# The value products of one half of each head group moved behind the last sigmoid, and image writes spread over the first stage

### Which function is being tuned?

```python
x = x + 0.5 * ffn(layernorm(x))          # ffn: tanh(h @ W1 @ W2 @ W3 + bias)
x = x + attn(layernorm(x))
x = x + 0.5 * ffn(layernorm(x))

def attn(x):                              # 16 heads of 8 features
    q, k, v = (x @ W.T + b as [row, head, token, 8] for Wq, Wk, Wv)
    sim = (q @ k.T) / sqrt(8) / (abs(temperature) + 0.1)
    scores = 0
    for fi, freq in enumerate([31, 37, 41, 43, 47]):
        scores += alpha[head, fi] * sin(2 * pi * sim / freq + phi[head, fi])
    w = sigmoid(scores)
    w = w / (sum(w, axis=-1) + 1e-10)
    out = (w @ v) joined over heads @ Wo.T + bo
    return layernorm(out) * gamma + beta
```

### What was edited?

The second quad's 16 value products are issued right behind the first quad's, when the last sigmoid is done, ahead of the first angle sets that wait for sines. The first quad's are issued in four groups, each waiting for one sigmoid more. Value products of hT, key and query projections are issued in single matmuls at neighbouring angle sets, the projections in column halves. On the DMA queue, SyncE's loop of stage A is unrolled, and the first images are written from step 10 on in parts, with the second part behind the first pairs' loads. In stage A the normalisation of x1 moves from ScalarE to VectorE, and GpSimd leaves out its shift.

```diff
+            def first_images(row, turn, j):
+
+                if row == IMAGES_FROM:
+                    write_queries(0, 0)
+                if row == IMAGES_FROM + 1:
+                    write_keys(0, 0)
+                if row == IMAGES_FROM + 2:
+                    write_keys(0, 1)
+                if row == IMAGES_FROM + 3:
                     sp.wait_ge(b_cst, IMAGE_CONSTS * 16)
                     sp.wait_ge(s_ones, 5)
                     load_pair(0, 0)
+                if row == IMAGES_FROM + 4:
                     load_pair(0, 1)
-
+                    write_image(0, 1)
+
+            IMAGES_FROM = 10
             pipelined(sp, ((0, load_x), (0, load_rest), (0, store_image_constants), (4, store_x1), (6, store_hT),
-                           (6, first_hT), (4, first_pairs)))
+                           (6, first_hT), (0, first_images)), peeled=B // NS)
...
+            def project(bank, n, part, done):
+
+                cols = slice(part * L // 2, (part + 1) * L // 2)
+                mm = nc.tensor.matmul(ps[:, bank, cols], wqk[:, n, :], hT[:, cols], start=True, stop=True)
+                if part == 1:
+                    mm.then_inc(done, 1)
...
+            def values(bank, half, t):
+
+                mm = nc.tensor.matmul(ps[:, bank, VH * t:VH * (t + 1)], hT[:, P * t:P * (t + 1)],
+                                      wvT[:, VH * half:VH * (half + 1)], start=True, stop=True)
+                if t == TC - 1:
+                    mm.then_inc(b_vps, 1)
...
-            PIECES = tuple(set_of(m * BLOCKS) for m in (2, 4, 5, 7))
-            VALUES_AT, KEYS_AT, QUERIES_AT = (set_of(m * BLOCKS) for m in (19, 27, 32))
+            EARLY = TC
+            PIECES_FROM = SETS
+            PIECES = [(t, g) for t in range(EARLY, TC) for g in range(G)]
+            VALUES_FROM, KEYS_FROM, QUERIES_FROM = (set_of(m * BLOCKS) for m in (18, 27, 32))
...
                     if end:
-                        pe.wait_ge(b_o, b * NQ + 1 + COPY_CREDIT)
+                        pe.wait_ge(b_o, b * NQ + 2 + COPY_CREDIT)
                     for t in range(TC):
+                        pe.wait_ge(b_sig, b * UNITS_ROW + half * UNITS + G + t)
                         attend(b, QPH * half, t)
+                    if half == 0 and not last:
+                        pe.wait_ge(b_xq, b + 2)
+                    elif not end:
+                        pe.wait_ge(b_v, n_half + 2)
+                    pe.wait_ge(b_sig, b * UNITS_ROW + (half + 1) * UNITS)
+                    for t in range(TC if end else EARLY):
+                        attend(b, QPH * half + 1, t)
...
-                            (4, normalise(hn, lambda j: x1t[j], 1, a_n2)),
...
+            def normalise_x1(row, turn, j):
+                dve.wait_ge(m_rstd[1], row + 1)
+                for t in range(TC):
+                    last = nc.vector.tensor_scalar(hn[j][:, t, :], x1t[j][:, t, :], mv[:, j, 1, t, 0:1], rstd[:, j, 1, t:t + 1],
+                                                   ALU.subtract, ALU.mult)
+                last.then_inc(a_n2, 1)
```

More of the change, by code:

```diff
@@ L254, in pipelined @@
                         work(step - lag, (step - lag) // NS, (step - lag) % NS)
[L255 to L258, removed]
+            if peeled < B // NS:
+                with eng.Fori(peeled, B // NS) as i:
+                    for j in range(NS):
+                        for lag, work in stages:
+                            work(i * NS + (j - lag), i + (j - lag) // NS, (j - lag) % NS)
             for step in range(B, B + max(lag for lag, _ in stages)):
@@ L387, in first_hT, with write_queries @@
                     sp.dma_start(hT[:, :], hT_d[0]).then_inc(b_h, 16)
-            def write_image(n, part):
+            def write_queries(n, part):
                 heads = slice(part * H // 2, (part + 1) * H // 2)
@@ L398, in write_image, with write_keys @@
                     sp.dma_start(q_d[heads, HD * at:HD * (at + 1)].rearrange("h r f l -> h r (f l)"), src).then_inc(b_img[part], 16)
+            def write_keys(part, c):
+                heads = slice(part * H // 2, (part + 1) * H // 2)
+                rows_p = slice(part * P // 2, (part + 1) * P // 2)
+                for at, n_k in ((0, 2 * c), (1, 2 * c), (2, 2 * c + 1)):
+                    sp.dma_start(k_d[heads, c, HD * at:HD * (at + 1), :],
+                                 k_sp[rows_p, n_k, :].bitcast(F32)).then_inc(b_img[part], 16)
+            def write_image(n, part):
+                write_queries(n, part)
                 for c in range(2):
-                    for at, n_k in ((0, 2 * c), (1, 2 * c), (2, 2 * c + 1)):
-                        sp.dma_start(k_d[heads, c, HD * at:HD * (at + 1), :],
-                                     k_sp[rows_p, n_k, :].bitcast(F32)).then_inc(b_img[part], 16)
+                    write_keys(part, c)
             def load_pair(n, pair):
@@ L582, in spread_tables, with transposes @@
                                  start=True, stop=True).then_inc(s_wps, 1)
-            def transposes(src, bank, ready, done):
+            def transposes(src, bank, ready, done, copied=None):
                 def work(row, turn, j):
                     pe.wait_ge(ready, row + 1)
+                    if copied and not (isinstance(row, int) and row < 2):
+                        pe.wait_ge(copied, row - 1)
                     for t in range(TC):
@@ L607, in feed_forward, with project_keys, project_queries @@
                 return work
[L609 to L623, removed]
+            def project(bank, n, part, done):
[3 more added lines that the diff above has]
+                    mm.then_inc(done, 1)
+            def project_keys(b, part):
+                if part == 0:
+                    pe.wait_ge(b_h, (b + 1) * 16)
+                project(BK_B, 1, part, b_kps)
+            def project_queries(part):
+                project(BK_A, 0, part, b_qps)
+            def values(bank, half, t):
[3 more added lines that the diff above has]
+                    mm.then_inc(b_vps, 1)
             def first_projections(row, turn, j):
@@ L628, in first_projections @@
                     pe.wait_ge(s_tables, 1)
-                    project_keys(0)
-                    project_queries(0)
-                    values(V_FIRST, 0)
+                    for part in range(2):
+                        project_keys(0, part)
+                    for part in range(2):
+                        project_queries(part)
+                    for t in range(TC):
+                        values(V_FIRST, 0, t)
             pipelined(pe, ((2, feed_forward(A_FF, a_c1, a_ff)),
@@ L636, in _ @@
                            (1, spread_tables),
-                           (4, transposes(hn, A_TR, a_n2, a_t2)),
+                           (4, transposes(hn, A_TR, a_n2, a_t2, a_c2)),
                            (0, first_projections)), peeled=2)
@@ L655, in angle_set, with attend @@
                 mm.then_inc(b_t, 1)
-            def attend(b, q, t):
+            def attend(b, q, t, heads=range(G)):
                 bank = (BK_B, BK_A)[q % QPH]
-                if t == 0:
-                    pe.wait_ge(b_sig, b * UNITS_ROW + G * (q + 1))
-                for g in range(G):
+                for g in heads:
                     mm = nc.tensor.matmul(ps[R * g:R * (g + 1), bank, :], v_s[:, t, q * G + g, :],
@@ L665, in attend @@
                                           start=(t == 0), stop=(t == TC - 1))
-                if t == TC - 1:
-                    mm.then_inc(b_pv, 1)
-            PIECES = tuple(set_of(m * BLOCKS) for m in (2, 4, 5, 7))
-            VALUES_AT, KEYS_AT, QUERIES_AT = (set_of(m * BLOCKS) for m in (19, 27, 32))
+                    if t == TC - 1 and g == G - 1:
+                        mm.then_inc(b_pv, 1)
+            EARLY = TC
+            PIECES_FROM = SETS
+            PIECES = [(t, g) for t in range(EARLY, TC) for g in range(G)]
+            VALUES_FROM, KEYS_FROM, QUERIES_FROM = (set_of(m * BLOCKS) for m in (18, 27, 32))
             def row(b, first, last):
@@ L680, in row @@
                         angle_set(b, half, s)
-                        if s == PIECES[0]:
+                        if s == PIECES_FROM:
                             pe.wait_ge(b_v, n_half + 1)
[L684 to L698, removed]
+                        if PIECES_FROM <= s < PIECES_FROM + len(PIECES) and not (first and half == 0):
+                            t, g = PIECES[s - PIECES_FROM]
+                            attend(pb, pq, t, (g,))
+                        if VALUES_FROM <= s < VALUES_FROM + TC and not end:
+                            if s == VALUES_FROM:
+                                if first and half == 0:
+                                    pe.wait_ge(b_xq, 1)
+                                else:
+                                    pe.wait_ge(b_o, n_half * QPH + COPY_CREDIT)
+                            values(BK_A, nh, s - VALUES_FROM)
+                        if half == 0 and not last:
```

(13 more changed lines are left out.)

### What did one profiled run look like?

How to read it: one execution, slowest core, us unless ns; L and a number is a source line. 1 busy time by engine, 2 the same in 40 slices (tenths; PEclk the granted TensorE clock), 3 DMA queues, 4 the chain that set the end, 5 groups by cost and what they waited for, 6 DMA issues and landing times.

```text
span 3265.8 us, 31415 instructions
## 1 busy us (share of the span) xinstructions
PE 2207.8 (68%) x8129; PEld 1094.0 (33%) x8129; DVE 2669.8 (82%) x2158; ACT 3032.3 (93%) x2390; POOL 109.9 (3%) x153
## 2 busy tenths in 40 slices
PE   5467766666676666666676666677666666667658
PEld 4333333333333332333333333333333233333236
DVE  5298787878888787879878787888878787987767
ACT  5599999999999999999999999999999999999966
POOL 3100000000000000000000000000000000000025
PEclk8699998898999889889988988899988988998975
DMA  3535343434434343343534343443434434353233
GB/s 117 177 82 141 69 108 96 101 94 102 126 76 122 75 109 97 96 113 82 142 68 106 97 100 92 102 126 74 122 77 107 100 96 113 82 139 68 60 103 107
DMA packets 95399, 331.67 MB, mean 102 GB/s; under 512 B 24059, under 2 KB 25090, under 8 KB 72706
## 3 DMA queue, kind: packets, MB, share of 16 engines
q1 hardware_dynamic: 95362, 331.24, 40.6%
HBM read 223.42 MB, written 107.74 MB: 101 GB/s over the span
## 4 chain that ended last, share of the span: by engine, by line
ACT 57%; issue 16%; PE 13%; DVE 9%; SPq 2%; ACTq 1%; DMA 1%; POOL 0%; DVEq 0%; POOLq 0%
ACT sins L822 42%; ACT acc L829 11%; DVE acc L1032 8%; PE ps L653 8%; PE ps L663 3%; ACT L829 1%; ACT L822 1%; ACT acc L781 1%; PE ps L621 1%; SPq L401 1%; ACTq L820 1%; PE ps L589 1%; PE ps L604 0%; DVE sins L910 0%; PE ps L727 0%
## 5 line engine op out<-in xcount | busy, mean ns | idle before, releaser
L822 ACT ACTIVATE sins<-ps 128x1536 f32<-128x1536 f32 (+1 forms) x1728 | 2317.9, 1501 | 95.2 <-PE ps L653 94.4
L653 PE MATMUL ps<-qt,kt 128*128 128x512 f32 x5120 | 1683.3, 442 | 748.9 <-ACT sins L822 685.6
L1032 DVE SCALAR_TENSOR_TENSOR acc<-acc,ratio,sins 128x2048 f32<-128x2048 f32 x768 | 1748.1, 2343 | 0.0
L653 PEld LDWEIGHTS ps<-qt,kt 128*128 128x128 f32 x5120 | 867.3, 195 | 1629.3 <-ACT sins L822 1437.7
L1032 DVE SCALAR_TENSOR_TENSOR acc<-sins,ratio 128x2048 f32<-128x2048 f32 x256 | 592.7, 2346 | 380.5 <-ACT sins L822 380.4
L663 PE MATMUL ps<-acc,v_s 128*32 128x512 f32 x2048 | 345.2, 797 | 231.1 <-ACT acc L829 231.1
L829 ACT ACTIVATE acc<-acc,alpha_s 128x2048 f32<-128x2048 f32 x256 | 488.0, 1989 | 0.4
L663 PEld LDWEIGHTS ps<-acc,v_s 128*32 128x32 f32 x2048 | 62.4, 135 | 416.5 <-ACT acc L829 231.0
L1041 DVE COPY o_sb<-ps 128x512 f32<-128x512 f32 x64 | 43.8, 685 | 137.6 <-PE ps L663 137.6
L759 POOL TENSOR_TENSOR acc<-acc,gb_bc 128x512 f32<-128x512 f32 x16 | 20.7, 1295 | 3038.5 <-DMA acc<-x_scratch 3038.1
L781 ACT ACTIVATE acc<-acc,sins 128x128 f32<-128x128 f32 x192 | 77.6, 484 | 31.5 <-POOL sins L750 31.3
(11 more groups left out here) (93 smaller groups left out, 517.8 us busy)
## 6 DMA issues: line engine op xcount, KB each, us to landing
qt<-q_image SPq DMA_DIRECT2D x512, 320.0 KB, 5.8
q_image<-q_hi SPq DMA_DIRECT2D x64, 640.0 KB
kt<-k_image SPq DMA_DIRECT2D x256, 128.0 KB, 6.8
k_image<-k_sp SPq DMA_DIRECT2D x192, 128.0 KB
q_image<-q_lo SPq DMA_DIRECT2D x32, 640.0 KB
acc<-in_L_attn_x SPq DMA_DIRECT2D x16, 256.0 KB, 2.8
x_scratch<-acc SPq DMA_DIRECT2D x16, 256.0 KB, 3.0
hT_scratch<-acc SPq DMA_DIRECT2D x16, 256.0 KB, 3.2
```

The lines of the kernel that those rows point to most:

```text
L653: mm = nc.tensor.matmul(ps[:, (s % SETS) * BANKS_SET + i, :], kt[:, slot, a, P * kb:P * (kb + 1)], qt[:, slot, f, :], start=True, stop=True)
L822: act.activation(ring[:, at:at + hi - lo, :], ps[:, bank:bank + hi - lo, :], ACT.Sin, scale=-TWO_PI_DOWN).then_inc(b_sin, 1)
L1032: ins = nc.vector.scalar_tensor_tensor(out=acc[:, unit, :], in0=before, scalar=ratio[:, h, f - 1:f], in1=sins[:, m % SINS, :], op0=ALU.mul ...
```

### How fast was the old version?

| | |
|---|---|
| median of 3 runs | 3267.54 us (3265.74 to 3270.12) |
| profiled execution | 3267.58 us, span 3265.8 us |
| ScalarE (ACT) busy | 3032.3 us, 93% |
| VectorE (DVE) busy | 2669.8 us, 82% |
| TensorE (PE) busy | 2207.8 us, 68% |
| GpSimd (POOL) busy | 109.9 us, 3% |
| chain that ended last | ACT 57%, issue 16%, PE 13%, DVE 9% |

### Faster or slower?

Run time went down by 2.6%.

| | before | after |
|---|---|---|
| median of 4 runs | 3266.84 us | 3181.10 us (3179.81 to 3181.53) |
| span of the profiled execution | 3265.8 us | 3179.3 us |

The ratio is 0.9737 with a 95% interval of 0.9723 to 0.9752: 2.6% faster.

What follows compares the result with a forecast made beforehand. The prediction took ScalarE to bound the kernel's middle, idling before its sines for TensorE's angles. From 3267.5 us it took 53 for the passages and 16 for the start, giving 3198 us, range 3168 to 3228.

Steps and rivals of the forecast that it cites:

- the mechanism: Attention-stage passages between half rows: second quad follows the first at full clock, so ScalarE idles less before its sines.
- the sum: Whole kernel: 3267.5 us less 53 for the passages and 16 for the start, giving 3198 us.
- The term of the passages: 31 passages between half rows: one wait of about 1.3 us replaces 3.0, saving 53 us.
- One wait of about 1.3 us: Each passage: ScalarE has work until 1648.6, its next angles are ready near 1649.9.
- Projections and values in single matmuls: Attention stage: single matmuls move almost nothing, as no wait stands there.
- The term of the start: Stage A: spread image writes let the first sine come near 140 rather than 155.8, saving 16 us.
- The way to a slower kernel: Passages: TensorE stays at half clock, second quad takes 6.6 us, start gains nothing, time 3308 us; slower had chance 0.04.
- one reason of the forecast: Passages: full clock is kept up because TensorE hardly pauses, so the second quad takes 4 x 1.0 us.

### Why the prediction came out right, and which terms of it did not

The time of 3198 us was forecast with a range of 3168 to 3228; 3181.1 us was measured. The direction and the mechanism held, but three sizes in the sum were off and partly cancelled. That the time fell inside the range owes something to luck: the passages gave 36 us more than forecast, which alone would have led to 3162 us, below the range; a start worth 12 us less and a last stage 7 us longer brought it back.

**Main cause.** The 31 passages from one half row of the attention stage to the next became shorter, because the second quad's products no longer stand between angle sets that ScalarE waits for. With TensorE's part of the change alone, and image writes and normalisation as before, the kernel took 3181.04 us, against 3181.10 with the whole change and 3266.84 before. From the first sine to the last sigmoid the span shrank from 2982.9 to 2893.6 us, 2.9 us a passage. Before, in one passage of the timeline, the last of TensorE's work ahead of a new half ended 3.7 us before the next angle set; that set and the first of four pieces of value products then ran at a granted clock of 0.50, with 1.65 and 1.94 us. ScalarE had 2.00 us of idle time behind this one combination (1.17 to 2.00 us over the 31 passages). After, the second quad starts with the end of the last sigmoid, runs at full clock in 3.64 us and leaves 0.52 us of idle time.

**How the saving divides.** With the four pieces left between angle sets but moved to sets 8 to 14, where the clock is full, the kernel took 3205.0 us and the same stage 2920.4 us. So about 62.5 us of the 89.3 were won by where the pieces stand. The greater part of these is the meeting of piece and half clock: in the half-clock stretches ScalarE's waits fell from 64.5 to 19.3 us. Another 14 us are other places for the pieces that ran at full clock (waits of 29.7 us before, 16.0 then), so the clock alone is not the whole of it. The last 26.8 us are what remains of the half clock and of the pieces' length.

**The term of the passages was mis-sized: 53 us forecast, 89 measured.** One wait of about 1.3 us was forecast; it was 0.52 us, and 19.3 us in all instead of 94.4. ScalarE's waits for angles, before and after (total, times, longest):

```profile
ACT sins L822 <- PE ps L653: 94.4, 155, 2.0
...
ACT sins L862 <- PE ps L683: 19.3, 38, 0.7
```

The forecast gave the second quad 4.0 us, where it took 3.64, and added a full angle set and a hand-over; from the end of the last sigmoid to the third set of sines it measured 4.6 us (1597.94 to 1602.55) where the forecast's times give 5.4. The forecast also counted idle time only. A sine behind a wait takes 1.45 us, and one that follows directly adds 2.79 - 1.45 = 1.34 us. With 155 waits before and 38 after, the sines' busy time fell by 13.8 us, which together with the 75.1 us of idle time gives the 89 us.

The Trainium skill, "ScalarE: Activation LUTs", section "What ACT_TABLE_LOAD costs", says that ACTIVATEs back to back overlap by about 93 ns. The 0.11 us here (1.45 - 1.34) are close to it.

**Projections and values in single matmuls: no sign of a gain, as forecast.** Before the change ScalarE had 155 waits for angles, which is 5 for each of 31 passages, and all of them stood in the first 20 us of a half, none at those matmuls. No run changed these matmuls alone.

**The term of the start was mis-sized: 16 us forecast, 4 measured.** The forecast counted the queue's issue times and about 20 us of work behind the last x row's load, and took the row's data for there when issued. The load went out at 110.8, earlier than the forecast 118, and 20.9 us of work did follow its data, but the data came only at 130.9 us, behind the image writes in flight. With the second image part written behind all of stage A the first sine came at 135.4 instead of 151.7 us, and the kernel took 3162.0 us.

**Left out of the sum: the last stage, 6.9 us longer.** Its code is the same. The granted clock by stretches (columns: stretch, length, busy time and count of PE, PEld, DVE, ACT and POOL, granted clock, DMA share, GB/s) differs. Before:

```profile
3172.00:3188.00 16.00, 13.18 (x67) 10.08 (x66) 14.62 (x65) 11.29 (x28) 10.68 (x14) 0.82 0.70 206
3188.00:3219.00 31.00, 28.26 (x101) 22.00 (x100) 27.98 (x120) 18.66 (x45) 20.33 (x26) 0.50 0.46 144
3219.00:3232.00 13.00, 10.18 (x56) 7.42 (x54) 10.86 (x49) 10.16 (x25) 7.86 (x11) 0.89 0.38 122
```

And after:

```profile
3065.00:3141.00 76.00, 66.01 (x227) 50.21 (x228) 58.35 (x268) 44.22 (x110) 46.07 (x56) 0.50 0.56 164
3141.00:3157.00 16.00, 13.12 (x67) 9.94 (x67) 13.68 (x67) 10.60 (x26) 9.35 (x13) 0.82 0.09 33
```

In these parts of the stage the clock was raised in two stretches before and in one after; at half clock TensorE was busy for 87% to 91% of the time. That the missing stretch is what cost the 6.9 us is likely and not shown, and why the clock rises in one stretch and not in another stays open. In the five experiments this stage took 131 to 134 us, so the 127.1 of before were not met again.

**The way to a slower kernel did not occur, and one reason of the forecast wasn't needed.** That way had the second quad at half clock with 6.6 us. The forecast had the clock kept up because TensorE hardly pauses between the quads. Even with the first quad issued in one go, and pauses of 0.94 to 2.63 us in front of the second, the second took 3.64 us and the kernel 3180.4 us.

### What carries over to other kernels?

Where two engines hand buffers to each other in turn with little slack, work that is long against the gap between two steps belongs where the waiting engine has stock: here the table load and two finished sets, 4.1 us for a quad of 3.64. It is best joined to what ran just before, while the clock is up. What hurt most was such work in a stretch at half clock: look at the granted clock right behind each pause of TensorE, not at its mean. Products that fill four column groups should stay together (issued singly, they made the kernel 290 us slower), and a small load that a stage waits for belongs ahead of bulk writes, since its cost is when it lands and not when it is issued.

### What did the runs show of the hardware that was not expected?

- One value product to 32 columns takes 1.04 us, four to four column groups 1.07 us. Issuing them singly made the kernel 3471.4 us.
- Full clock outlasted a pause of 2.63 us of TensorE; in the kernel before, after a pause of 3.7 us, the next angle set ran at half clock.
- TensorE stayed at half clock for 76 us of the last stage while it was busy for 66.0 of them.
- A load of 256 KB behind image writes was usable 20 us after its issue (110.8 to 130.9 us); the median of such loads over the kernel is 3.0 us from issue to landing.
